# A graph and expert kernel: the count loop moved inside a branch, and one expert's loads moved behind a gather

## The chip, the core and the metric

The kernel runs on one NeuronCore of a Trainium2 chip. The metric is the time of one execution in microseconds on that core, the median over several executions. Lower is better.

## The reference

A block of a graph network followed by a mixture of experts, on 1,250 nodes of 512 features and 20,000 edges sorted by destination.

```python
x = x + gnn(layernorm(x), edges, W1, b1, W2, b2)
#   twice: h = x @ W;  out[d] = sum over edges s->d and the self loop of
#   h[s] * rsqrt(deg[s]) * rsqrt(deg[d]);  + b;  relu between the two
x = x + ffn(layernorm(x), router_w, router_b, fc1_w, fc1_b, fc2_w, fc2_b)
#   logits over 8 experts, the two best per row, softmax weights of these two;
#   each expert: (silu(h1) * h2) @ fc2.T + b, with h1, h2 the halves of x @ fc1.T + b
```

## The kernel before, in words

The program is written by hand for five engines, each with its own instruction stream; semaphores order them. Nothing is scheduled by a tool, so the order of the code is the order of work.

**Graph part.** The edges become a dense table of counts, C[source, destination] (1,280 x 1,280, tile `CT`), so that each aggregation is a product with that table. TensorE (`pe`) first forms h = x @ W1 for seven row tiles (L480, with the transposes of L462), then runs the **count loop**: for each of 20 blocks of 64 destinations, a loop on registers (`pe.Fori`) over the groups of edges that the block touches, whose bounds are loaded from the tile `rng_i` for four blocks at a time (L355). In each round VectorE makes four one-hot tiles `hot` (L1000) and TensorE makes two products of 320 columns with each (L575), into two PSUM banks. After each block two closing products (L579, L580) end the sums, and ScalarE copies the banks into `CT` (L755). The first six blocks also carry what is left of x @ W1.

**The branch on the counts' form.** `many_i` is one number, 1 if some node has a degree over 4,000, which never happens with these inputs. `either(large, products)` emits an If with the products on full float32 counts (`CTx`) and an Else with the same products on the faster float32r form (`CT`); the Else is what runs. TensorE has two: round `aggregate1` (L613, 12 tiles of 20 products each, hi and lo parts of h; behind the first tile stand 10 products that spread 1/sqrt(degree), L597) and round `aggregate2` (L648). Between them stands h1 @ W2 (L633). Before the first of the two, TensorE loads `many_i` into a register (L591) and waits until all 20 blocks are copied (`ct_made`).

**Expert part.** Rows are sorted by expert through DRAM. The table of row numbers comes out of TensorE (L683); VectorE writes `next_i` (L1129), and GpSimd gathers 128 rows of `expert_inputs` into `xg` by an indirect DMA (L1277, `load_x`). TensorE turns them (L1317) and starts on the first expert: products in three parts (L1337) on weight chunks of 1 MB, whose upper and lower halves ScalarE (L135, L1391) and VectorE (L139, L1442) make. An expert has six chunks; nine places hold them (`RING`), so three chunks of the second expert can be in before the first ends. SyncE (`sp`) issues all plain loads, in the order of its code:

```python
sp.wait_ge(out_stored, 16 * NT)
load_bias(0)
load_bias(1)
for c in range(RING - CH):
    load_chunk(1, c)
sp.wait_ge(table_made, 1)
```

`load_bias(e)` is a 1 MB load spread over the partitions (L1231) and one of 256 KB (L1234); `load_chunk` is L1238. `x_loaded` counts the gathers.

Of the kernel before, what the change touches and what calls it, by code (L numbers as in the profile page):

```python
# [26 lines left out]
P = 128  # L27
# [3 lines left out]
NT = -(-N // P)  # L31
NP = NT * P
TAIL = N - (NT - 1) * P
EG = 4
GE = -(-EDGES // (EG * P))
ET = EG * GE
LAST = -(-EDGES // P)
B = 64
NB = NP // B
HOTW = NT * B  # L40
# [4 lines left out]
ACT_HOT = 72  # L45
ACT_BATCH = 8
DVE_PARTS = 5
PE_EARLY = 7
KD = D // P
# [121 lines left out]
def graph_block(nc, outer, env):  # L171
# [20 lines left out]
    stat_s = at("stat_s", [P, ET, P], BF16, 0)  # L192
# [33 lines left out]
    hot = at("hot", [P, EG, HOTW], BF16, HOT_AT)  # L226
# [27 lines left out]
    eye_b = sb("eye_b", [P, P], BF16)  # L254
    zero_b = sb("zero_b", [P, 1], BF16)
    many = sb("many", [P, 1], F32)
    many_b = sb("many_b", [P, 1], BF16)
    many_i = sb("many_i", [1, 1], I32)
# [10 lines left out]
    ones_b = sb("ones_b", [P, P], BF16)  # L269
# [25 lines left out]
    pool_made = sem("pool_made")  # L295
# [11 lines left out]
    ranges_made = sem("ranges_made")  # L307
    apart_made = sem("apart_made")
    stat_act = sem("stat_act")
    stat_dve = sem("stat_dve")  # L310
# [6 lines left out]
    h_ps = sem("h_ps")  # L317
    hot_made = [sem(f"hot_made{j}") for j in range(EG)]
    hot_free = [sem(f"hot_free{j}") for j in range(EG)]
    counts_ps = sem("counts_ps")  # L320
    ct_made = sem("ct_made")
# [5 lines left out]
    many_found = sem("many_found")  # L327
    hhi_made = sem("hhi_made")
# [25 lines left out]
    def block_bounds(engine, b):  # L354
        _, v = nc.values_load_multi_w_load_instructions(  # L355
            rng_i[0:1, b:b + 4, :].rearrange("p b q -> p (b q)"), engines=[engine], min_val=0, max_val=LAST,
            bass_reorder=False,
            skip_runtime_bounds_check_because="no edge lies in a group from LAST on")
        return [(nc.s_assert_within(v[2 * q], 0, LAST - 1, skip_runtime_bounds_check_because="under the end"),
                 v[2 * q + 1]) for q in range(4)]  # L360
# [90 lines left out]
    def _(pe):  # L451

        def either(large, products):
# [3 lines left out]
            with pe.Else():  # L457
                products(CT, lambda part: part)

        def transposes(t, of, to):  # L460
            for k in range(KD):
                tr = pe.transpose(to[:, k * P:(k + 1) * P], of[:, k * P:(k + 1) * P], ident[:, :])  # L462
            return tr

        def turn_x(t):
            pe.wait_ge(xn_made, t + 1)
            if t >= 2:
                pe.wait_ge(xnT_made, t - 1)
            transposes(t, xn[:, t % 2, :], bank(6 + t % 2)).then_inc(xnT_ps, 1)

        def h_quarter(t, k):
            if k == 0:
                if t == 0:
                    pe.wait_ge(w1_in, 16)
                pe.wait_ge(xnT_made, t + 1)
                free = [s for s in range(t) if H_BANKS[s] == H_BANKS[t]]
                if free:
                    pe.wait_ge(hhi_made, free[-1] + 1)
                    pe.wait_ge(hlo_made, free[-1] + 1)
            return pe.matmul(bank(H_BANKS[t]), xnT[:, t % 2, k, :], Wg[:, k, :],  # L480
                             start=(k == 0), stop=(k == KD - 1))
# [53 lines left out]
            turn_x(t)  # L535


        n_hot = pe.alloc_register("pe_hot")
        pe.reg_mov(n_hot, 0)
        pe.wait_ge(ranges_made, 1)  # L540
        pe.wait_ge(many_found, 1)
        pe.wait_ge(stat_act, ACT_HOT // ACT_BATCH)
        pe.wait_ge(stat_dve, DVE_PARTS)
        pe.wait_ge(hhi_made, 2)
        pe.wait_ge(hlo_made, 2)
        pe.wait_ge(pool_made, 18)
        for j in range(EG):
            pe.sem_inc(hot_free[j], 1)

        for b in range(NB):  # L550
            if b % 4 == 0:
                bounds = block_bounds(mybir.EngineType.PE, b)
            first, last = bounds[b % 4]

            left, right = bank(2 * (b % 2)), bank(2 * (b % 2) + 1)
            if b == 1:
                pe.wait_ge(hhi_made, PE_EARLY - 1)
                pe.wait_ge(hlo_made, PE_EARLY - 1)
            if b >= 2:
                pe.wait_ge(ct_made, b - 1)  # L560
            t, r = b * B // P, b % (P // B)
            own, other = (left, right) if t < NT // 2 else (right, left)
            at_own = t % (NT // 2) * B

            pe.matmul(own[:, at_own:at_own + B], eye_b[:, :], eye_b[:, r * B:(r + 1) * B],
                      start=True, stop=False, skip_group_check=True)
            pe.matmul(other[:, 0:1], eye_b[:, :], zero_b[:, :], start=True, stop=False, skip_group_check=True)
            with pe.Fori(first, last, EG) as i:
                pe.reg_add(n_hot, n_hot, 1)
                for j in range(EG):  # L570

                    pe.wait_ge(hot_made[j], n_hot)
                    of_source = stat_s[:, j:ET, :][:, bass.ds(i, 1), :].rearrange("p a n -> p (a n)")
                    for o, half in ((left, 0), (right, 1)):
                        mm = pe.matmul(o[:, 0:HOTW // 2], of_source,  # L575
                                       hot[:, j, half * HOTW // 2:(half + 1) * HOTW // 2],
                                       start=False, stop=False, skip_group_check=True)
                    mm.then_inc(hot_free[j], 1)
            pe.matmul(left[:, 0:1], eye_b[:, :], zero_b[:, :], start=False, stop=True, skip_group_check=True)  # L579
            pe.matmul(right[:, 0:1], eye_b[:, :], zero_b[:, :], start=False, stop=True,  # L580
                      skip_group_check=True).then_inc(counts_ps, 1)
            late = PE_EARLY + b // 2
            if late < NT:
                for k in range(KD // 2):
                    mm = h_quarter(late, KD // 2 * (b % 2) + k)
                if b % 2 == 1:
                    mm.then_inc(h_ps, 1)
                elif late + 2 < NT:
                    turn_x(late + 2)

        large = pe.value_load(many_i[0:1, 0:1], min_val=0, max_val=1)  # L591

        def spread_dis():

# [2 lines left out]
                pe.matmul(flat[:, t * P:(t + 1) * P], ones_f[:, :], diag[:, t % 8, :],  # L597
                          start=(t % 4 == 0), stop=True, skip_group_check=True).then_inc(disbc_ps, 1)

        pe.wait_ge(ct_made, NB)  # L600

        def aggregate1(counts, view):

            n = 0
            for lo, hi in GROUPS:
                for j in range(KD):
                    if n >= 2:
                        pe.wait_ge(agg1_scaled, n - 1)
                    for i in range(2 * NT):
                        k, part = i % NT, (hhi, hlo)[i // NT]  # L610
                        if n == 0:
                            pe.wait_ge((hhi_made, hlo_made)[i // NT], k + 1)
                        mm = pe.matmul(bank(3 + n % 2)[:, 0:hi - lo], view(part[:, k, j * P:(j + 1) * P]),  # L613
                                       counts[:, k, lo:hi], start=(i == 0), stop=(i == 2 * NT - 1))
                    mm.then_inc(agg1_ps, 1)
                    if n == 0:
                        spread_dis()
                    n += 1
# [517 lines left out]
def expert_block(nc, outer, env):  # L1136
# [91 lines left out]
    @program("sync")  # L1228
    def _(sp):
        def load_bias(e):  # L1230
            sp.dma_start(bias[e % 2][:, :, :, :].rearrange("p q g n -> p (q g n)"),  # L1231
                         fc1b[e:e + 1, :].rearrange("a n -> (a n)").partition_broadcast(P))\
              .then_inc(bias_in[e % 2], 16)
            sp.dma_start(bias2[:, e % 3, :], fc2b[e:e + 1, :].rearrange("a n -> (a n)").partition_broadcast(P))\  # L1234
              .then_inc(bias_in[e % 2], 16)

        def load_chunk(e, c):
            sp.dma_start(loaded(e, c), wall[e * CH + c, :, :]).then_inc(slots_in[place(e, c)], 16)  # L1238


        sp.wait_ge(agg2_ps, NT)
        sp.wait_ge(out_stored, 16 * NT)
        load_bias(0)
        load_bias(1)
        for c in range(RING - CH):
            load_chunk(1, c)
        sp.wait_ge(table_made, 1)
        for e in range(EX - 1):
            last = sp.value_load(gstart[0:1, e + 1:e + 2], min_val=1, max_val=MAXT)
            for c in range(CH):  # L1250

                if c < 4:
                    sp.wait_ge(fc1_ps, 4 * last + c)
                elif c == 4:
                    sp.wait_ge(half_ps, last)
                else:
                    sp.wait_ge(y_ps, last + 1)
                sp.sem_inc(tick, 1)
                n = CH * e + c + RING
                if n < CH * EX:  # L1260
                    load_chunk(n // CH, n % CH)
            if e + 2 < EX:
                sp.wait_ge(bias_free, e + 1)
                load_bias(e + 2)
# [290 lines left out]
```

## Time and profile before

| | us |
|---|---|
| median of 3 runs | 766.72 (765.62 to 767.67) |
| profiled execution, its own time | 768.93 |
| its span | 767.2 |
| mean granted TensorE clock | 0.963 of full speed |
| TensorE busy | 699.3 (91% of the span) |
| VectorE busy | 480.1 (63%) |
| ScalarE busy | 269.7 (35%) |
| share of TensorE in the chain that ended last | 79% |

The profile gives the busy time of each engine, the chain of work that ended last (followed back from the last instruction to what released it), a timeline of instructions, and the granted clock of TensorE and the busy share of the 16 DMA engines in any stretch. "issue" in the chain is time in which an engine waited for nothing that the profile shows. PE is TensorE, PEld its weight loads, DVE VectorE, ACT ScalarE, POOL GpSimd, SP SyncE; q behind a name is that engine's sequencer. Matmul ends are modelled.

### The profile page before, as it was taken

To read this page: it belongs to the slowest core of one execution; us is meant where nothing else is said; L and a number is where in the kernel's file an instruction comes from. 1 tells how busy PE (TensorE), PEld (TensorE's weight loads), DVE (VectorE), ACT (ScalarE), POOL (GpSimd) and SP (SyncE) were. 2 spreads that over 40 slices of the span, in tenths; PEclk is the share of its full clock that TensorE was granted. 3 is DMA by queue.
4 is the path that set the end of the run, shared out by engine and by line. 5 is a ranking of instruction groups with operands and counts; after the bars stand their busy time and mean duration, and the time that the engine had idled before them with its cause. 6 is when DMAs were issued, how large, how long until landed. Compare 5 with 4: busy or idle time off the path is not lost.

```text
span 767.2 us, 10781 instructions
## 1 busy us (share of the span) xinstructions
PE 699.3 (91%) x3555; PEld 538.0 (70%) x3555; DVE 480.1 (63%) x959; ACT 269.7 (35%) x381; POOL 101.3 (13%) x83
## 2 busy tenths in 40 slices
PE   3876999979999994499999999999999999999993
PEld 1533545568988884387887887887878787888882
DVE  6778878814326787475468468477778685365442
ACT  5465112223421226042144244245555552141121
POOL 3000000000000000212121122122222232111111
PEclk9988999989999997599999999999999999999997
DMA  6000001000006623612291491676675842242111
GB/s 239 1 1 0 0 1 56 0 3 1 1 0 225 243 83 114 266 28 35 69 375 28 129 338 27 202 252 242 211 266 188 306 147 41 51 169 43 28 28 28
DMA packets 22969, 85.64 MB, mean 112 GB/s; under 512 B 4458, under 2 KB 4714, under 8 KB 15760
## 3 DMA queue, kind: packets, MB, share of 16 engines
q1 hardware_dynamic: 17216, 71.62, 24.8%
q0 software_dynamic: 5712, 13.48, 9.2%
q8 instruction: 25, 0.41, 0.2%
q14 instruction: 16, 0.13, 0.1%
HBM read 72.85 MB, written 12.24 MB: 111 GB/s over the span
## 4 chain that ended last, share of the span: by engine, by line
PE 79%; DVE 9%; ACT 5%; issue 4%; DMA 1%; DVEq 0%; POOL 0%; ACTq 0%; SPq 0%; POOLq 0%
PE ps L1337 41%; PE ps L575 8%; PE ps L613 6%; PE ps L648 6%; PE ps L480 6%; PE ps L1317 5%; DVE wlo L1442 5%; PE ps L633 4%; ACT whi L1391 2%; PE ps L462 1%; DMA xg<-expert_inputs,next_i 1%; DVE ysb L1430 1%; DVE a L1457 1%; ACT xnT L707 1%; ACT apart L697 1%
## 5 line engine op out<-in xcount | busy, mean ns | idle before, releaser
L1337 PE MATMUL ps<-whi,xlo 128*128 128x512 f32 x384 | 106.2, 398 | 0.0
L1337 PE MATMUL ps<-whi,xhi 128*128 128x512 f32 x384 | 104.1, 393 | 0.7 <-ACT xhi L1386 0.7
L1442 DVE TENSOR_TENSOR wlo<-raw,whi 128x2048 fp32r<-128x2048 f32 x45 | 101.6, 2285 | 2.8 <-ACT whi L1391 2.8
L1337 PE MATMUL ps<-wlo,xhi 128*128 128x512 f32 x384 | 103.3, 391 | 0.0
L1399 ACT ACTIVATE ahi<-ps 128x512 fp32r<-128x512 f32 x48 | 28.8, 599 | 167.0 <-PE ps L1317 167.0
L1337 PEld LDWEIGHTS ps<-whi,xhi 128*128 128x128 f32 x384 | 72.5, 189 | 16.7 <-ACT xhi L1386 1.1
L1337 PEld LDWEIGHTS ps<-wlo,xhi 128*128 128x128 f32 x384 | 72.4, 189 | 15.6
L1337 PEld LDWEIGHTS ps<-whi,xlo 128*128 128x128 f32 x384 | 70.9, 190 | 13.8
L1277 POOL DMA_INDIRECT xg<-expert_inputs,next_i x26 | 40.9, 1572 | 277.7 <-DVE next_i L1437 258.9
L1391 ACT ACTIVATE whi<-raw 128x2048 fp32r<-128x2048 f32 x42 | 77.2, 1906 | 0.0
L1000 DVE TENSOR_SCALAR hot<-iota,key 128x640 bf16<-128x640 f16 x208 | 66.7, 381 | 16.2 <-PE ps L575 12.1
L575 PE MATMUL ps<-hot,stat_s 128*128 128x320 bf16 x416 | 67.3, 309 | 3.3 <-issue 0.8
L1270 POOL DMA_INDIRECT out<-ysb,row_i x25 | 53.0, 2120 | 88.8 <-ACT ysb L1382 88.8
L1461 DVE TENSOR_TENSOR alo<-ps,ahi 128x512 fp32r<-128x512 f32 x48 | 33.1, 690 | 49.4 <-ACT ahi L1399 49.4
L1337 PE MATMUL ps<-whi,alo 128*128 128x512 f32 x192 | 58.6, 406 | 0.0
L575 PEld LDWEIGHTS ps<-hot,stat_s 128*128 x416 | 34.6, 100 | 30.5 <-issue 18.2
L1448 DVE TENSOR_TENSOR t<-ps,bias 128x512 f32<-128x512 f32 x48 | 33.0, 688 | 34.7 <-PE ps L1337 34.6
L1337 PE MATMUL ps<-whi,ahi 128*128 128x512 f32 x192 | 54.6, 406 | 0.0
L1453 DVE TENSOR_TENSOR a<-ps,bias 128x512 f32<-128x512 f32 x48 | 33.0, 689 | 31.1 <-PE ps L1337 31.1
L1337 PE MATMUL ps<-wlo,ahi 128*128 128x512 f32 x192 | 52.4, 394 | 0.0
L480 PE MATMUL ps<-Wg,xnT 128*128 128x512 f32 x80 | 43.7, 690 | 6.9 <-ACT xnT L707 4.2
L1337 PEld LDWEIGHTS ps<-whi,alo 128*128 128x128 f32 x192 | 36.3, 189 | 7.6
(206 smaller groups left out, 901.3 us busy)
## 6 DMA issues: line engine op xcount, KB each, us to landing
raw<-in_wall SPq DMA_DIRECT2D x48, 1024.0 KB, 6.0
bias<-in_fc1b SPq DMA_DIRECT2D x8, 1024.0 KB, 7.9
xres<-in_x SPq DMA_DIRECT2D x3, 768.0 KB, 6.4
expert_inputs<-xn SPq DMA_DIRECT2D x9, 256.0 KB, 2.1
out<-xres SPq DMA_DIRECT2D x9, 256.0 KB
Wg<-in_W SPq DMA_DIRECT2D x2, 1024.0 KB, 7.9
bias<-in_fc2b SPq DMA_DIRECT2D x8, 256.0 KB, 8.9
xg<-expert_inputs,next_i POOLq DMA_INDIRECT x26, 5.3
```

The costliest lines, as they stand in the source:

```text
L480: return pe.matmul(bank(H_BANKS[t]), xnT[:, t % 2, k, :], Wg[:, k, :], start=(k == 0), stop=(k == KD - 1))
L575: mm = pe.matmul(o[:, 0:HOTW // 2], of_source, hot[:, j, half * HOTW // 2:(half + 1) * HOTW // 2], start=False, stop=False, skip_group_che ...
L613: mm = pe.matmul(bank(3 + n % 2)[:, 0:hi - lo], view(part[:, k, j * P:(j + 1) * P]), counts[:, k, lo:hi], start=(i == 0), stop=(i == 2 * N ...
L648: mm = pe.matmul(bank(3 + m % 2), counts[:, k, m * P:(m + 1) * P], view(part[:, k, :]), start=(i == 0), stop=(i == 2 * NT - 1))
L1000: v.tensor_scalar(hot[:, j, :], iota[:, :], key[:, j:ET][:, bass.ds(i, 1)], float(-HOTW * b), ALU.subtract, ALU.is_equal).then_inc(hot_mad ...
L1270: pool.indirect_dma_start(out, bass.IndirectOffsetOnAxis(row_i[:, :], 0), ysb[:, :], None, compute_op=ALU.add).then_inc(y_added, 16)
L1277: pool.indirect_dma_start(xg[:, :], None, rows_dram, bass.IndirectOffsetOnAxis(next_i[:, :], 0)).then_inc(x_loaded, 16)
L1317: tr = pe.transpose(to[:, k * P:(k + 1) * P], of[:, k * P:(k + 1) * P], ident[:, :])
L1337: mm = pe.matmul(o, l[:, k, :], w(e, c)[:, k, :], start=start and n == 0, stop=stop and n == len(steps) - 1)
L1391: act.activation(whi_flat(place(e, c)), loaded(e, c), ACT.Copy).then_inc(hi_act, 1)
L1442: v.tensor_tensor(wlo_flat(place(e, c)), loaded(e, c), whi_flat(place(e, c)), ALU.subtract)\
L1461: v.tensor_tensor(alo[:, q, :, :].rearrange("p k n -> p (k n)"), bank(4 + q), ahi[:, q, :, :].rearrange("p k n -> p (k n)"), ALU.subtract)\
```

## The change

Three edits.

1. On TensorE the load of `many_i` and the wait for it move ahead of the count loop, and the loop itself, as the function `count_edges`, moves inside `aggregate1`, and so inside both arms of the branch. The code of the loop thus stands twice in the stream.
2. Behind the loop and ahead of the wait for `ct_made`, a new function `turn_over` issues 16 products of 128 columns (bfloat16) into PSUM bank 7, whose result nobody reads.
3. On SyncE `load_chunk(1, 0..2)` waits for the first gather (`x_loaded`), and `load_bias(1)` moves behind these chunks.

```diff
+        def turn_over(b, n):
+            for _ in range(n):
+                pe.matmul(bank(b)[:, 0:P], eye_b[:, :], ones_b[:, :], start=True, stop=True)
...
+        pe.wait_ge(many_found, 1)
+        large = pe.value_load(many_i[0:1, 0:1], min_val=0, max_val=1)
+
         n_hot = pe.alloc_register("pe_hot")
-        pe.reg_mov(n_hot, 0)
-        pe.wait_ge(ranges_made, 1)
-        pe.wait_ge(many_found, 1)
...
-        large = pe.value_load(many_i[0:1, 0:1], min_val=0, max_val=1)
+        def count_edges():
+            pe.reg_mov(n_hot, 0)
+            pe.wait_ge(ranges_made, 1)
...
-        pe.wait_ge(ct_made, NB)
-
         def aggregate1(counts, view):
+            count_edges()
+            turn_over(7, 16)
+            pe.wait_ge(ct_made, NB)
...
         load_bias(0)
-        load_bias(1)
+
+        sp.wait_ge(x_loaded, 16)
         for c in range(RING - CH):
             load_chunk(1, c)
+        load_bias(1)
         sp.wait_ge(table_made, 1)
```

The other engines' streams are the same but for line numbers, nine or eleven higher behind the edits (L613 is now L622, L1238 is L1247, L1277 is L1286).

**Where the branch stands.** TensorE at the end of its work on x @ W1 and the start of the count loop, before (`rng_i` holds the bounds):

```order
L480 MATMUL ps<-Wg,xnT 128x512 x4
L462 MATMUL ps<-ident,xn 128x128 x8
L355 TENSOR_LOAD rng_i
L565 MATMUL ps<-eye_b 128x64
L567 MATMUL ps<-zero_b,eye_b 128x1
L568 UNCONDITIONAL_BRANCH
```

The same place now:

```order
L485 MATMUL ps<-Wg,xnT 128x512 x4
L467 MATMUL ps<-ident,xn 128x128 x8
L544 TENSOR_LOAD many_i
L544 ISA x2
L455 COMPARE_AND_BRANCH
L355 TENSOR_LOAD rng_i
L573 MATMUL ps<-eye_b 128x64
L575 MATMUL ps<-zero_b,eye_b 128x1
```

The load of `many_i` and the branch now come ahead of the loop; what follows them here is the arm that does not run, 359 rows of it, and the jump goes over these to a second copy of the loop.

**The end of the count loop.** TensorE from the closing products of the last block on, before:

```order
L579 MATMUL ps<-zero_b,eye_b 128x1
L580 MATMUL ps<-zero_b,eye_b 128x1
L591 TENSOR_LOAD many_i
L591 ISA x2
L455 COMPARE_AND_BRANCH
L613 MATMUL ps<-CTx,hhi 128x512 x10
L613 MATMUL ps<-CTx,hlo 128x512 x10
```

Now, in the arm that runs:

```order
L587 MATMUL ps<-zero_b,eye_b 128x1
L588 MATMUL ps<-zero_b,eye_b 128x1
L463 MATMUL ps<-ones_b,eye_b 128x128 x16
L622 MATMUL ps<-CT,hhi 128x512 x10
L622 MATMUL ps<-CT,hlo 128x512 x10
L603 MATMUL ps<-diag,ones_f 128x128 x10
```

No load and no jump is left between the loop and the first aggregation; the 16 products of `turn_over` stand there instead.

**SyncE's loads at the start of the expert part.** Before (the bias tiles are `bias0`, `bias1` and `bias2`; `raw` 56 to 58 are places 6 to 8):

```order
L397 DMA expert_inputs<-cw 98x8
L1231 DMA bias_115<-in_fc1b 128x2048
L1234 DMA bias_117<-in_fc2b 128x512
L1231 DMA bias_116<-in_fc1b 128x2048
L1234 DMA bias_117<-in_fc2b 128x512
L1238 DMA raw_56<-in_wall 128x2048
L1238 DMA raw_57<-in_wall 128x2048
L1238 DMA raw_58<-in_wall 128x2048
L1249 TENSOR_LOAD gstart
```

Now:

```order
L397 DMA expert_inputs<-cw 98x8
L1240 DMA bias_115<-in_fc1b 128x2048
L1243 DMA bias_117<-in_fc2b 128x512
L1247 DMA raw_56<-in_wall 128x2048
L1247 DMA raw_57<-in_wall 128x2048
L1247 DMA raw_58<-in_wall 128x2048
L1240 DMA bias_116<-in_fc1b 128x2048
L1243 DMA bias_117<-in_fc2b 128x512
L1260 TENSOR_LOAD gstart
```

The second expert's bias is now behind its chunks, and the first of the three chunks carries the new wait.

## Rows read from the trace of the kernel before

**Rows 1.** Chain of waits in order of time: start us, us, what

```profile
153.34 0.71 ACT CT L755
154.05 4.10 issue
158.15 7.56 PE ps L613 x20
165.71 2.23 PE ps L597 x20
...
236.54 13.86 PE ps L648 x60
...
256.65 4.66 PE ps L648 x20
...
309.28 8.22 DMA xg<-expert_inputs,next_i
```

**Rows 2.** Instruction fetches among the DMAs, 153.5 to 158.15: queue, packets, MB, share

```profile
q8 instruction: 2, 0.03, 3.4%
```

**Rows 3.** Windows, 154 to 164: us, busy by engine, clock, DMA share, GB/s

```profile
154.00:157.00 3.00, 0.00 (x0) 0.00 (x0) 1.66 (x8) 0.04 (x1) 0.00 (x0) 1.00 0.05 11
157.00:158.10 1.10, 0.00 (x0) 0.00 (x0) 0.00 (x0) 0.00 (x0) 0.00 (x0) 0.56 0.00 0
160.00:164.00 4.00, 4.00 (x11) 3.10 (x10) 0.00 (x0) 0.00 (x0) 0.00 (x0) 0.50 0.00 0
```

**Rows 4.** Timeline at the loop's end: start us, us, instruction

```profile
153.14 0.16 PE L580 MATMUL ps<-zero_b,eye_b 128*128 128x1 bf16 x1
```

**Rows 5.** Timeline at the loop's start: start us, us, instruction, idle before

```profile
62.58 1.04 PE L462 MATMUL ps<-ident,xn 128*128 128x128 f32 x8
66.75 1.06 ACT L700 ACTIVATE stat_s<-apart 128x1024 bf16<-128x1024 f16 x1
69.34 0.21 PE L565 MATMUL ps<-eye_b 128*128 128x64 bf16 x1 [5.73 <-issue]
```

**Rows 6.** The tile many_i: duration ns min/median/max, start us

```profile
L591 PEldq TENSOR_LOAD <-many_i x1: 308/308/308, 153.1 to 153.1; - x1
```

**Rows 7.** Timeline: nine bfloat16 products of 72 columns

```profile
298.83 0.51 PE L676 MATMUL ps<-mem_b,ones_b 128*128 128x72 bf16 x9
```

**Rows 8.** Page, costliest groups: the count loop's products (416 in rounds of 8)

```profile
L575 PE MATMUL ps<-hot,stat_s 128*128 128x320 bf16 x416 | 67.3, 309 | 3.3 <-issue 0.8
```

**Rows 9.** Instruction fetches, 231 to 237, around the second branch

```profile
q8 instruction: 2, 0.03, 2.1%
```

**Rows 10.** Timeline around the first gather and the first expert

```profile
301.90 0.36 SPq L1231 DMA_DIRECT2D bias<-in_fc1b  x1
308.39 2.29 DVE L139 TENSOR_TENSOR wlo<-raw,whi 128x2048 fp32r<-128x2048 f32 x1
309.28 2.32 POOL L1277 DMA_INDIRECT xg<-expert_inputs,next_i  x1 [10.13 <-issue]
337.00 0.60 PE L1317 MATMUL ps<-ident,xg 128*128 128x128 f32 x4
338.13 5.52 ACT L1391 ACTIVATE whi<-raw 128x2048 fp32r<-128x2048 f32 x3
```

**Rows 11.** Windows, 312 to 322, the same columns as rows 3

```profile
312.00:318.00 6.00, 0.46 (x2) 0.46 (x3) 0.23 (x2) 0.00 (x0) 0.00 (x0) 0.50 1.02 429
320.00:322.00 2.00, 1.74 (x4) 1.45 (x5) 0.93 (x2) 0.21 (x1) 0.96 (x1) 0.50 0.02 6
```

**Rows 12.** DMA issues, 301 to 303 and 296 to 330: engine op xcount, KB each, us to landing

```profile
bias<-in_fc2b SPq DMA_DIRECT2D x1, 256.0 KB, 6.1
...
raw<-in_wall SPq DMA_DIRECT2D x3, 1024.0 KB, 14.2
```

**Rows 13.** The gather issued at 340.3: its issue's ns, and us to its landing

```profile
L1277 POOL DMA_INDIRECT xg<-expert_inputs,next_i x1: 2966/2966/2966, 340.3 to 340.3; - x1
DMA to landing us min/median/max: 5.4/5.4/5.4
```

More of the change, by code:

```diff
@@ L535, in _ @@
             turn_x(t)
+        pe.wait_ge(many_found, 1)
+        large = pe.value_load(many_i[0:1, 0:1], min_val=0, max_val=1)
         n_hot = pe.alloc_register("pe_hot")
-        pe.reg_mov(n_hot, 0)
-        pe.wait_ge(ranges_made, 1)
-        pe.wait_ge(many_found, 1)
[L542 to L589, printed above, removed]
@@ L591, in _ @@
-        large = pe.value_load(many_i[0:1, 0:1], min_val=0, max_val=1)
+        def count_edges():
+            pe.reg_mov(n_hot, 0)
+            pe.wait_ge(ranges_made, 1)
+            pe.wait_ge(stat_act, ACT_HOT // ACT_BATCH)
+            pe.wait_ge(stat_dve, DVE_PARTS)
+            pe.wait_ge(hhi_made, 2)
+            pe.wait_ge(hlo_made, 2)
+            pe.wait_ge(pool_made, 18)
+            for j in range(EG):
+                pe.sem_inc(hot_free[j], 1)
+            for b in range(NB):
+                if b % 4 == 0:
+                    bounds = block_bounds(mybir.EngineType.PE, b)
+                first, last = bounds[b % 4]
+                left, right = bank(2 * (b % 2)), bank(2 * (b % 2) + 1)
+                if b == 1:
+                    pe.wait_ge(hhi_made, PE_EARLY - 1)
+                    pe.wait_ge(hlo_made, PE_EARLY - 1)
+                if b >= 2:
+                    pe.wait_ge(ct_made, b - 1)
+                t, r = b * B // P, b % (P // B)
+                own, other = (left, right) if t < NT // 2 else (right, left)
+                at_own = t % (NT // 2) * B
+                pe.matmul(own[:, at_own:at_own + B], eye_b[:, :], eye_b[:, r * B:(r + 1) * B],
+                          start=True, stop=False, skip_group_check=True)
+                pe.matmul(other[:, 0:1], eye_b[:, :], zero_b[:, :], start=True, stop=False, skip_group_check=True)
+                with pe.Fori(first, last, EG) as i:
+                    pe.reg_add(n_hot, n_hot, 1)
+                    for j in range(EG):
+                        pe.wait_ge(hot_made[j], n_hot)
+                        of_source = stat_s[:, j:ET, :][:, bass.ds(i, 1), :].rearrange("p a n -> p (a n)")
+                        for o, half in ((left, 0), (right, 1)):
+                            mm = pe.matmul(o[:, 0:HOTW // 2], of_source,
+                                           hot[:, j, half * HOTW // 2:(half + 1) * HOTW // 2],
+                                           start=False, stop=False, skip_group_check=True)
+                        mm.then_inc(hot_free[j], 1)
+                pe.matmul(left[:, 0:1], eye_b[:, :], zero_b[:, :], start=False, stop=True, skip_group_check=True)
+                pe.matmul(right[:, 0:1], eye_b[:, :], zero_b[:, :], start=False, stop=True,
+                          skip_group_check=True).then_inc(counts_ps, 1)
+                late = PE_EARLY + b // 2
+                if late < NT:
+                    for k in range(KD // 2):
+                        mm = h_quarter(late, KD // 2 * (b % 2) + k)
+                    if b % 2 == 1:
+                        mm.then_inc(h_ps, 1)
+                    elif late + 2 < NT:
+                        turn_x(late + 2)
```

## The prediction

> **What bounds the kernel.** The chain of waits is TensorE's for 79% of the span, so I went along it and looked for places where TensorE does not compute. Two are large, and the change touches both.
>
> The first is between the count loop and the first aggregation. The last copy of the counts ends at 154.05, then stand 4.10 us of issue, then 20 products in 7.56 us, where the same number takes 4.66 us later [rows 1]. In these 4.10 us two instruction fetches of 16 KB run and nothing else on that queue [rows 2]: TensorE has jumped over the arm that does not run and waits for code. The granted clock is 1.00 until 157, and falls to 0.50, that is 1.2 instead of 2.4 GHz, shortly after; it is still 0.50 to 164 [rows 3]. So the gap is paid twice, as idle time and as slow products.
>
> The second is the first gather of the expert part: 8.22 us in the chain from its issue to its landing [rows 1]. TensorE and VectorE have nothing to do meanwhile, and the 16 DMA engines are full (share 1.02, 429 GB/s) until 318, then almost idle (0.02) from 320 [rows 11]. The traffic is the second expert's bias and three chunks, wanted much later: ScalarE reads the first of these chunks at 338.13 [rows 10].
>
> **The branch moved ahead of the loop.** Removed behind the loop: one load of `many_i` (0.31 us) [rows 6] and the jump. The load ran before the last copy had ended, so only the 4.10 us count. After the change TensorE follows L580, issued at 153.14 [rows 4], with 16 products of 128 columns. The trace has no such product. Nine of 72 columns at the half clock take 0.51 us, 0.057 each [rows 7]; 20 float32 ones of 128 columns 2.23 us, 0.11 each [rows 1]. That bounds the 16 at 0.9 and 1.8 us. I take 0.06 each, near the lower end, because they are bfloat16 and run at the full clock: 1.0 us. They end at about 154.15, 0.1 us after the copy, and the wait for `ct_made` is then open. The first aggregation starts at 154.15 instead of 158.15: **-4.0 us** (bounds -4.1 and -3.2). By the Trainium skill (TensorE: Matmul & The Clock Gate, section "Wait — 56ns, not 53.3ns?") a warm 128-column product starts every 55.6 ns, which would end the 16 at 154.05 and make the term -4.1; no run here shows it yet.
>
> **The clock.** TensorE now has no gap there: loop, 16 products, aggregation. The clock was 1.00 right up to the gap and fell only some 3.8 us into it [rows 3, 4], so I expect it to stay: 7.56 becomes 4.66 us, **-2.9 us** (bounds -2.9 and 0).
>
> **What the same jump costs in its new place.** TensorE's last work before the loop ends at 63.62; it then waits for ScalarE's last `stat_s`, which ends at 67.81, and starts at 69.34 [rows 5]. `many_i` is long made there, since the matching flag is set before the first `lower_h`. The cover is 67.81 - 63.62 = 4.2 us; load and jump need 0.31 + 4.10 = 4.4 us. Left over: **+0.2 us**. If the sequencer reaches the load while TensorE still works, nothing is left; if it must fetch again behind the load of the bounds, or every wait that stands ahead of the loop is now passed late, up to +1.5. A gain is excluded, since ScalarE sets the start. VectorE's first one-hots wait for TensorE's signal at this place, and move with it. Once that cover is gone the jump costs its whole 4.1 us.
>
> The second branch, before `aggregate2`, has its code at another place now. Today it costs nothing visible: the 60 products of L648 follow at once at 236.54 [rows 1], while two fetches run between 231 and 237 [rows 9], hidden because the sequencer is ahead of the array. With other borders of the code blocks it may come up to about 2 us later, or not; I take 0.
>
> **SyncE's loads.** The first bias stays in front: its last part lands 6.1 us after its issue [rows 12], at about 308.4, before the gather's descriptors are out. The gather is issued at 309.28 and its issue takes 2.32 us, beside VectorE's L139, which is unchanged [rows 10]. A gather at 340.3 with an equally long issue (2.97 us), with no bulk load beside it, lands 5.4 us after its start, 2.4 behind the end of its issue [rows 13]. So the first now lands at 309.28 + 2.32 + 2.4 = 314.0 instead of 317.5: **-3.5 us** (bounds 0, if something other than the loads holds it, and -4.0). All of it is on the chain: TensorE's turn, ScalarE's copy and the first product follow, each waiting for the one before.
>
> What the wait delays is behind it on SyncE: three chunks, the second bias, then loads that wait for the first expert's products anyway. The chunks start at 314 instead of 304 and took 14.2 us each behind the biases [rows 12], so they are in by 329 at the latest; ScalarE wants them at 338.13 - 3.5 = 334.6 [rows 10]. Slack 6 us. The second gather, issued 2 to 3 us behind the first's landing, now shares the DMA engines with them, as the first did; at 8.2 us it lands by 326, and TensorE turns its rows at 337.0 - 3.5 [rows 10]. What is late next in the expert part is thus unchanged, the chain of issue, gather, transposes and copy.
>
> **Sum.** -4.0 - 2.9 + 0.2 - 3.5 = **-10.2 us**. The profiled execution took 768.93 us, so it would take 758.7. The median of the runs was 766.72, 2.2 lower, and 10.2 less is **756.5 us**. A measurement of this kernel can tell about 0.3%, 2.3 us, from no change.
>
> **Rivals.**
> - *The clock falls anyway* (8%). For it: 16 short products are light work. Against: at the end of the loop the clock is 1.00, and the 16 products close the gap. Time: 756.5 + 2.9 = 759.4.
> - *The jump isn't covered before the loop* (12%). For it: cover and cost differ by 0.2 us only. Against: the first is waiting time in full view. Time: 757 to 760.6.
> - *The gather isn't held by the loads* (12%), but by its own 128 rows; then nothing comes of the third edit. For it: no gather at this place has been seen without the loads. Against: the one at 340.3 [rows 13]. Time: 760.0.
> - *Slower: the loop fetches its code again and again* (3%). Two fetches of 16 KB stand in the 4.10 us stall [rows 1, 2]. If a round of the loop in its new place straddled a border of code blocks, and TensorE kept no older block behind a jump, each jump back there would cost up to 4.1 us. Three such rounds, 12.3 us, eat the 10.2 gained; the loop has 416 / 8 = 52 rounds in 20 blocks [rows 8], and with one block of four rounds hit the time would be 756.5 + 16.4 = 772.9. Against: the loop's instructions are the same as before, in an unrolled stretch of the same length, and there all idle time before the 416 products is 3.3 us [rows 8]. The Trainium skill (Runtime: NRT & Kernel Launch, Instruction fetch mechanics) says that a taken branch to a target outside the two code pages held must fetch it first; the trace agrees at the first branch, with its two fetches.
> - *Two small gains only*, by several of these at once (3%): 764.5 to 766.7, no change that can be told.
>
> **Numbers.** The forecast itself has 62%, with a range of 755 to 758.3 from the 0.8 us of the 16 products, 1.5 around the loop's start and some 0.5 of the gather. Reaching to the single rivals gives 754.3 to 760.2, which leaves out about 2 in 10. Faster 0.94, same 0.03, slower 0.03: only the fourth rival is slower.
>
> **What the profile will show.** Right, if the 4.10 us of issue behind the last copy are gone and the first aggregation starts within 0.3 us of it; if the clock reads 1.00 throughout from there and its 20 products take 4.7 us; if two instruction fetches stand between 63 and 68 and the loop starts by 69.6; if the gather lands 4.7 us after its start and the second expert's chunks are in before ScalarE asks. Wrong, if the loop starts after 70.5, if 0.50 shows behind it, if TensorE idles inside the loop, or if the landing stays over 7 us.

## The result, and the profile after

| | before | after |
|---|---|---|
| median, us | 767.19 (4 runs) | 757.0 (4 runs, 756.03 to 759.09) |
| profiled execution | 768.93 | 756.51 |
| its span | 767.2 | 754.5 |
| mean granted clock | 0.963 | 0.972 |

The ratio of the times is 0.9864, with a 95% interval of 0.9838 to 0.9891: 10.2 us less in the medians. The median before is of the three runs given above and a fourth, of 768.99. The two profiled executions differ by 12.4 us, 2.2 more than that; where these come from is told below.

The chain of waits of the changed kernel (start us, us, what) at the places of [rows 1]:

```profile
149.52 0.92 PE ps L463 x16
150.43 4.74 PE ps L622 x20
...
226.04 13.90 PE ps L657 x60
...
299.65 4.66 DMA xg<-expert_inputs,next_i
304.36 1.98 PE ps L1328 x8
307.07 11.75 PE ps L1348 x40
```

The 4.10 us of issue are gone, the first 20 products take 4.74 instead of 7.56 us, and the gather lands after 4.66 instead of 8.22. The timeline at the loop's end, to set beside [rows 4]:

```profile
149.36 0.16 PE L588 MATMUL ps<-zero_b,eye_b 128*128 128x1 bf16 x1
...
149.38 1.05 PE L463 MATMUL ps<-ones_b,eye_b 128*128 128x128 bf16 x16
149.57 0.70 ACT L764 ACTIVATE CT<-ps 128x640 fp32r<-128x640 f32 x1 [0.61 <-PE ps L588]
...
150.33 2.58 PE L622 MATMUL ps<-CT,hhi 128*128 128x512 f32 x10
```

From the last closing product to the first of the aggregation it is 0.97 us, where it was 5.01 (153.14 to 158.15). The copy ends at 150.27; the 16 products, 0.06 us each, are over at 150.43, 0.16 us behind it. The windows (us, busy by engine, granted clock, DMA share, GB/s) show no fall of the clock there:

```profile
150.00:155.00 5.00, 5.00 (x28) 4.12 (x26) 1.66 (x8) 0.27 (x1) 0.00 (x0) 1.00 0.01 3
155.00:165.00 10.00, 10.00 (x56) 8.63 (x55) 4.20 (x6) 5.82 (x6) 0.00 (x0) 1.00 0.00 1
```

The start of the count loop, beside [rows 5, 6], first the timeline and then the tile `many_i`:

```profile
64.49 1.06 ACT L709 ACTIVATE stat_s<-apart 128x1024 bf16<-128x1024 f16 x1
...
66.81 0.21 PE L573 MATMUL ps<-eye_b 128*128 128x64 bf16 x1 [5.45 <-ACT hhi L721]
```

```profile
L544 PEldq TENSOR_LOAD <-many_i x1: 489/489/489, 58.4 to 58.4; - x1
```

The load runs at 58.4, two us before TensorE's last transposes: its sequencer is that far ahead. Two instruction fetches of 16 KB run between 60 and 65, where there was none, and the loop starts 1.26 us behind the last `stat_s`, where it was 1.53. The jump is there, and nobody waits for it.

DMA issues from 299 to 330 (engine op xcount, KB each, us to landing), for the traffic that was moved:

```profile
raw<-in_wall SPq DMA_DIRECT2D x3, 1024.0 KB, 6.9
bias<-in_fc1b SPq DMA_DIRECT2D x1, 1024.0 KB, 11.8
bias<-in_fc2b SPq DMA_DIRECT2D x1, 256.0 KB, 13.1
```

The chunks are issued at 304.3 and are in long before ScalarE's L1402 at 325.4; that instruction still stands right behind the copy of the second tile's rows, as before. The second gather pays for the move: issued at 307.1, beside the chunks, it lands after 6.8 us, where the one of before, issued at 320.3 when they were in, took 3.4. The chain does not wait for it.

**The 2.2 us too many** lie outside what the change moves. The chain before, ahead of the loop:

```profile
14.62 6.64 PE ps L480 x8
...
38.17 5.13 PE ps L480 x8
```

and after:

```profile
14.92 5.51 PE ps L485 x8
...
37.34 3.70 PE ps L485 x8
```

These are the same products, and they alone differ by 2.6 us. For the second group the granted clock shows why: it read 0.50 from 38 to 41 before, and 1.00 from 37 to 42 after. For the first it reads 1.00 in both profiles, so the cause of that 1.1 us stays open. The loop is 1.25 us shorter, and here the clock was low for less long. The windows at its start, before and then after:

```profile
68.30:75.20 6.90, 5.75 (x23) 3.29 (x24) 4.53 (x13) 0.57 (x1) 0.00 (x0) 0.51 0.00 0
66.30:69.80 3.50, 2.89 (x13) 1.67 (x14) 2.07 (x7) 0.30 (x1) 0.00 (x0) 0.52 0.00 0
```

The moved loop is not the reason for this: from its first product to its last closing one the loop took 82.6 us in experiment 5, where it stands in its old place, and 83.8 in experiment 2, where it is moved. Two places count the other way: the expert part's first 40 products are 0.5 us longer in the changed kernel's profile, the router's last 16 (L670) 1.3.

### The profile page after: what moved, and what is told of

Same layout as the page of the kernel before. It is cut to its first block, busy times and chain, and to the rows that moved or that the text cites. A ratio compares the mean times of both kernels' runs of the same rounds, so it can differ in the third digit from the quotient of the medians.

```text
span 754.5 us, 10813 instructions
## 1 busy us (share of the span) xinstructions
PE 695.9 (92%) x3571; PEld 537.8 (71%) x3571; DVE 479.9 (64%) x959; ACT 269.7 (36%) x381; POOL 101.1 (13%) x83
## 4 chain that ended last, share of the span: by engine, by line
PE 80%; DVE 9%; ACT 5%; issue 4%; DMA 1%; DVEq 0%; POOL 0%; ACTq 0%; SPq 0%; POOLq 0%
PE ps L1348 42%; PE ps L583 8%; PE ps L657 6%; PE ps L622 6%; PE ps L485 5%; PE ps L1328 5%; DVE wlo L1453 5%; PE ps L642 4%; ACT whi L1402 2%; PE ps L467 1%; PE ps L670 1%; DVE ysb L1441 1%; ACT xnT L716 1%; DVE a L1468 1%; ACT apart L706 1%
## 5 line engine op out<-in xcount | busy, mean ns | idle before, releaser
L1402 ACT ACTIVATE whi<-raw 128x2048 fp32r<-128x2048 f32 x42 | 77.2, 1905 | 0.0
L1009 DVE TENSOR_SCALAR hot<-iota,key 128x640 bf16<-128x640 f16 x208 | 66.5, 382 | 14.9 <-PE ps L583 10.7
L485 PE MATMUL ps<-Wg,xnT 128*128 128x512 f32 x80 | 41.2, 656 | 6.9 <-ACT xnT L716 4.2
```

Source lines behind the costliest of these rows:

```text
L1009: v.tensor_scalar(hot[:, j, :], iota[:, :], key[:, j:ET][:, bass.ds(i, 1)], float(-HOTW * b), ALU.subtract, ALU.is_equal).then_inc(hot_mad ...
L1402: act.activation(whi_flat(place(e, c)), loaded(e, c), ACT.Copy).then_inc(hi_act, 1)
```

## The experiments

Each time stands as the ratio to the kernel before, run on the same chip in the same group, with its 95% interval; the medians of before were 766.6 to 766.9.

**1. The loads' edit alone.**

```diff
         load_bias(0)
-        load_bias(1)
+        sp.wait_ge(x_loaded, 16)
         for c in range(RING - CH):
             load_chunk(1, c)
+        load_bias(1)
```

> The kernel before with the loads' edit alone: the second expert's three chunks wait for the first gather and its bias stands behind them. Theory (the first gather shares the DMA engines with these loads, and only that is paid): landing 4.7 us after the gather's start instead of 8.2, the jump's 4.1 us and the slow products behind it unchanged, time 3.5 us less, ratio 0.9954. Rival (the gather is held by its own 128 rows, and the shorter landing seen with the whole change comes from the other edits' shift in time): landing still about 8 us, ratio 1.000.

Measured: 763.77, ratio 0.996 (0.9938 to 0.9982). Its chain of waits:

```profile
153.03 4.22 issue
157.25 7.55 PE ps L613 x20
...
308.30 4.75 DMA xg<-expert_inputs,next_i
```

The landing is the theory's, the jump and the slow products are as before, and the interval holds the 0.9954 expected. The gain is the gather's and needs no other edit.

**2. The branch's edit alone** (the change with the loads in their old order), and once more.

> The whole change without the loads' edit. Theory (jump and clock add up and owe nothing to the loads): the gap between L588 and L622 is 1.0 us, the first 20 aggregation products take 4.7 us, the gather lands after 8.2 us, and the time is 6.7 us under the kernel before, ratio 0.9913. Rival (most of the 12.4 us between the two profiled executions belongs to the branch, whose edit also speeds the work on x @ W1 and the count loop): 9 us or more less, ratio 0.988 or lower, with the start of the loop 2 us earlier in this profile too.

> The branch's edit without the loads' edit, once more, since its first profile shows 1.5 us of idle TensorE ahead of the second branch's arm (L657), which the profile of the whole change, with the same code on TensorE, doesn't. Theory (whether the second jump is hidden hangs on how soon the next block of code was asked for, and varies from execution to execution): the gap may be 0 or 1.5 us, the median 761 to 763, again 1.5 us short of the 6.7 expected. Rival (it was chance of one group of runs): no gap, ratio 0.9913.

Measured: 0.9931 (0.9905 to 0.9957) and 0.9926 (0.9904 to 0.9947), medians 761.81 and 760.92. Both intervals hold the 0.9913 of the sum, but both middles are 1.0 to 1.4 us short of it. TensorE's timeline of the first at the second branch:

```profile
226.11 0.84 PE L642 MATMUL ps<-Wlo,h1hi 128*128 128x512 f32 x3
228.49 0.73 PE L657 MATMUL ps<-hhi,CT 128*128 128x512 f32 x2 [1.53 <-ACT hhi L801]
```

Here the second jump shows, with 1.5 us; in the second profile the gap is 0.3, in the whole change's 0. Ahead of it, from 219 to 224, the changed kernel's profile has two instruction fetches and this one has none; from 224 to 228 it has two:

```profile
q8 instruction: 2, 0.03, 5.6%
```

So it looks as if some executions ask for the next block of code late, together with the jump's, and TensorE's queue runs dry before both are there; the rows show the fetches and the gap, not which fetch ended it. TensorE's stream is the same in these kernels; what makes the sequencer ask sooner or later was not settled. Whether this accounts for the missing 1.0 to 1.4 us isn't either.

**3. The change without `turn_over`.**

```diff
             count_edges()
-            turn_over(7, 16)
             pe.wait_ge(ct_made, NB)
```

> The whole change without the 16 products whose result nobody reads. Theory (the clock falls only behind a gap of several us; what remains here is 0.9 us of waiting for the last copy): the first aggregation starts 0.1 us earlier, the clock stays at 1.00, its first 20 products take 4.7 us, time as with the whole change, ratio to the kernel before 0.986 to 0.987. Rival (the 16 products are what keeps the clock up): 0.50 shows behind the last copy, the 20 products take up to 7.6 us, ratio 0.990.

Measured: 757.5, ratio 0.9868 (0.9839 to 0.9897). Its chain:

```profile
150.72 0.71 ACT CT L763
151.43 0.04 issue
151.47 4.85 PE ps L621 x20
```

TensorE idles 0.8 us and the clock stays up all the same: it reads 1.00 in the 5 us behind. The aggregation starts 0.97 us behind the last closing product, exactly as with the 16 products. They do nothing that can be measured.

**4. The first branch's unused arm empty, nothing moved.**

```diff
             with pe.If(large != 0):
-                products(CTx, lambda part: part.bitcast(F32))
+                if products is not aggregate1:
+                    products(CTx, lambda part: part.bitcast(F32))
...
-        either(large, aggregate1)
+        either(large, aggregate1, aggregate1)
```

> The kernel before with the first branch's float32 arm left empty, which never runs with these inputs; nothing is moved. Theory (the 4.1 us are the fetch of code that lies beyond the 260 products of that arm): the jump is near, the idle time behind the last copy falls from 4.1 us to under 1 us, the clock stays up, the first 20 products take 4.7 us, time about 6.5 us less, ratio 0.9915. Rival (the load of the number, the branch itself or the wait behind a semaphore costs it, wherever the target lies): 4 us of issue remain and the ratio is 1.000.

Measured: 762.15, ratio 0.9926 (0.99 to 0.9952). Its chain:

```profile
150.58 0.71 ACT CT L756
151.29 0.32 issue
151.61 4.85 PE ps L614 x20
```

and TensorE's timeline at the second branch:

```profile
228.88 1.42 PE L649 MATMUL ps<-hhi,CT 128*128 128x512 f32 x5 [1.61 <-ACT hhi L793]
```

The load, the wait and the branch stand where they stood; only the distance is less, and 4.10 us become 0.32. The cost is the far target's. The Trainium skill (Runtime: NRT & Kernel Launch, Instruction fetch mechanics) says that a taken branch whose target lies outside the two code pages held has to fetch it before execution goes on; these rows agree, 4.10 us with the far target and 0.32 with the near one. The ratio is 0.8 us short of the 0.9915 expected, which lies in the interval, and here too the second branch, now at another place in the code, shows 1.6 us.

**5. Filling the gap instead of moving the jump.**

```diff
...
+        turn_over(7, 30)
         large = pe.value_load(many_i[0:1, 0:1], min_val=0, max_val=1)
+        turn_over(7, 30)
```

> The kernel before with nothing moved: 60 products of 128 columns are issued behind the count loop and ahead of the far jump, 30 on either side of the load of many_i, so that TensorE has some 3.4 us of work queued while its sequencer fetches code. Theory (the 4.1 us gap costs twice, as idle time and through the clock): the first aggregation still starts 4.1 us behind the last copy, but its first 20 products take 4.7 us instead of 7.6; 2.9 us less, ratio 0.9962. Rival (the sequencer cannot run ahead of 60 products, so the jump comes only when they are nearly done): the start is up to 3 us later still, ratio 1.000 or above. A second rival (such filling work doesn't hold the clock): 0.50 shows, ratio 1.000.

Measured: 767.81, ratio 1.0003 (0.9984 to 1.0021). The theory failed: there is no gain. The sign of the first rival shows, a later start, and that of the second too, the clock at 0.50. Its chain:

```profile
150.00 3.37 PE ps L462 x60
153.37 2.83 issue
156.20 7.72 PE ps L619 x20
```

its instruction fetches, 153.7 to 156.2:

```profile
q8 instruction: 1, 0.02, 2.3%
```

and the windows:

```profile
153.00:155.00 2.00, 0.37 (x7) 0.20 (x4) 0.00 (x0) 0.00 (x0) 0.00 (x0) 1.00 0.03 8
155.00:156.20 1.20, 0.00 (x1) 0.01 (x1) 0.00 (x0) 0.00 (x0) 0.00 (x0) 0.75 0.00 0
```

The last fetch before the start comes only when the 60 products are over, and the aggregation starts 1.3 us later behind the last closing product (L584) than before. The idle time shrank to 2.83 us, and the clock fell in it nevertheless. In this profile the work put ahead of the jump held the jump back.

**6. The second bias ahead of the wait.**

```diff
         load_bias(0)
+        load_bias(1)
         sp.wait_ge(x_loaded, 16)
...
-        load_bias(1)
```

> The whole change with the second expert's bias (1.25 MB) put back ahead of the wait, so that only the three chunks wait. Theory (the queue's loads go in order, and what is in front of the gather holds it as long as it lasts): both biases are done some 3 us after the first, at about 7 us behind the first issue, near the end of the gather's own issue; landing 4.7 to 5.7 us after its start, time at most 1 us over the whole change. Rival (any load in flight slows the gather, whatever its size): landing at 7 us or more, 2.5 us over the whole change.

Measured: 758.43, ratio 0.9881 (0.9845 to 0.9918); the landing:

```profile
303.87 4.81 DMA xg<-expert_inputs,next_i
```

4.81 us against 4.66: the bias's place is worth 0.15 us. What held the gather are the three chunks, 3 MB; this is read from one profile, as the times (758.43 here, 757.0 to 757.5 for the change) lie within the scatter.

**7 and 8. Products of 128 columns ahead of the first gather's rows**, 44 and then 80, into the bank that the next transposes overwrite:

```diff
+        for _ in range(80):
+            pe.matmul(bank(Y)[:, 0:P], eye_b[:, :], ones_b[:, :], start=True, stop=True)
         pe.wait_ge(x_loaded, 16)
         transposes(bank(Y), xg).then_inc(y_ps, 1)
```

> The whole change and, ahead of TensorE's wait for the first gathered rows, 44 products of 128 columns into the bank that the next transposes overwrite. Theory (behind the gather TensorE pays for the low clock as it did behind the first branch): they end ahead of the landing, the clock is back at 1.00 when the first expert starts, the 8 transposes take 1.1 us instead of 1.97 and the first 40 products 9.5 instead of 11.75; 2 to 3 us less than the whole change, ratio to the kernel before 0.983. Rival (what follows is paced by ScalarE's and VectorE's copies and not by the products, or 44 products are too little work for the clock): less than 0.7 us gained.

> The whole change with 80 instead of 44 products of 128 columns ahead of the wait for the first gathered rows. With 44 the clock rose at 302.2, TensorE ran dry at 302.7, and the clock fell again at 305.6. Theory (the products have to last until the rows are there): 0.11 us each until the clock rises, then 0.06 each, they end within 0.5 us of the landing, the clock stays up, the first 40 products of the first expert take 9.5 us instead of 11.8; 2.5 to 3.5 us less than the changed kernel, ratio to before 0.983. Rival (they last longer than the gather, or the clock falls anyway): up to 1 us more than the changed kernel, or no difference.

Measured: 44 gave 756.57, ratio 0.9858 (0.9825 to 0.9891), no difference from the change that can be told; 80 gave **753.75, ratio 0.9827 (0.9805 to 0.9848)**, beside 757.5 of the changed kernel in the same group, 3.7 us less. The windows with 44:

```profile
304.00:306.00 2.00, 1.10 (x8) 0.86 (x8) 0.23 (x2) 0.13 (x1) 0.00 (x0) 0.91 0.28 35
306.00:312.00 6.00, 5.48 (x13) 4.33 (x14) 3.58 (x3) 1.19 (x2) 2.44 (x2) 0.50 0.95 392
```

and the chain with 80:

```profile
299.69 7.10 PE ps L1337 x80
306.79 0.89 PE ps L1332 x8
...
308.42 9.38 PE ps L1354 x40
```

With 44 the clock is at 1.00 when the rows land, and is back at 0.50 by the end of the transposes: these take 1.11 us instead of 1.98, but the first 40 products 12.14. With 80 it rises at 305.1 and stays: the eight transposes take 0.89 instead of 1.98 us and the first 40 products 9.38 instead of 12.11 in the changed kernel's second profile. The second branch showed 1.3 us of idle TensorE in this profile. The 80 last 0.8 us longer than the gather, landed at 306.0, so some fewer may be better still; that was not tried.

**9. The same ahead of the count loop.**

```diff
+        pe.wait_ge(pool_made, 18)
+        turn_over(0, 28)
         large = pe.value_load(many_i[0:1, 0:1], min_val=0, max_val=1)
...
         def count_edges():
+            turn_over(0, 24)
```

> The whole change and products of 128 columns in TensorE's wait ahead of the count loop: 28 ahead of the load of many_i and the jump, 24 behind it. Theory (the loop starts at 0.50 in every profile so far and stays there for 3.4 to 6.8 us): the clock stays at 1.00 and the first rounds of the loop are quicker, 1.5 to 2.5 us less than the whole change. Rival (the first rounds wait for VectorE's one-hots, or the products delay the jump): no gain, or up to 1 us more.

Measured: 758.26, ratio 0.9877 (0.9845 to 0.9908), no gain over the change. Its chain:

```profile
61.63 1.56 PE ps L463 x28
63.19 3.11 issue
66.31 2.68 PE ps L463 x24
```

and the windows, the jump's first and then that of the 24 products:

```profile
63.00:66.30 3.30, 0.19 (x4) 0.02 (x1) 2.34 (x3) 3.27 (x9) 0.00 (x0) 1.00 0.02 5
66.30:69.80 3.50, 3.50 (x30) 3.15 (x31) 1.33 (x5) 0.58 (x2) 0.00 (x0) 0.51 0.02 5
```

The rival came true, in that the products delay the jump. The load of `many_i` now runs at 62.0 instead of 58.4, and the jump's 3.11 us stand behind the 28 products. The clock still reads 1.00 in them and about 0.50 from their end on, so that the 24 products take 0.11 us each. The loop starts at 68.78, 2.96 us behind the last `stat_s`, where it was 1.26. Now the jump is on TensorE's path, which the change had kept it off.

**10. The changed kernel with both unused arms empty.**

```diff
             with pe.If(large != 0):
-                products(CTx, lambda part: part.bitcast(F32))
+                pass
```

> The changed kernel with both float32 arms left empty, which never run with these inputs, so that no jump of TensorE's graph part is far. Theory (the first jump is free in its new place, the second has up to 1.5 us that show in some executions): the loop starts 1.2 to 1.3 us behind the last stat_s as in the changed kernel, no gap ahead of L657; time as the changed kernel or up to 1 us less. Rival (the moved jump still costs TensorE time ahead of the loop): the loop starts over 0.3 us sooner behind the last stat_s, and the time is that much less.

Measured: 757.01, ratio 0.9865 (0.9841 to 0.9888). Its chain at the start of the loop:

```profile
64.71 1.06 ACT stat_s L709
65.78 1.25 issue
```

1.25 us behind the last `stat_s`, as with the far jump (1.26), and no instruction fetch between 58 and 68. The distance of the moved jump costs nothing; load and branch are still there, and their own part isn't separated.

**11. The changed kernel again.**

> The changed kernel once more, beside the others of this group. Theory (the jump, the clock behind it and the gather add up to 10.2 us, and what else differed between the two profiled executions is the clock at places that the change doesn't touch): the gap behind the last copy, the 4.7 us of the first 20 products and the landing after 4.7 us come back to 0.1 us, the start of the count loop and the first 40 products of the expert part scatter by up to 3 us; ratio 0.985 to 0.988. Rival (the extra 2.5 us of the profiled execution are an effect of the change): they come back too.

Measured: 757.5, ratio 0.9876 (0.9852 to 0.9899). Its chain:

```profile
151.03 4.72 PE ps L622 x20
...
299.90 4.65 DMA xg<-expert_inputs,next_i
...
307.32 12.11 PE ps L1348 x40
```

What the change makes comes back to 0.02 us; the first 40 products of the expert part differ by 0.36.

## Why the prediction was right, and where it wasn't

- **The gap behind the loop**, -4.0: 5.01 became 0.97 us, -4.0. That the distance of the target costs it, and not the load or the branch, is shown by experiment 4.
- **The clock behind it**, -2.9: 7.56 became 4.74, -2.8. The forecast gave the 16 products as what closes the gap. Experiment 3 shows that they aren't needed: 0.8 us of idleness leaves the clock where it is. The term was right; this reason for it was one too many.
- **The jump in its new place**, +0.2, with "a gain is excluded": this step missed, in size and in sign. The prediction took the cover from the end of TensorE's last work. The load ran at 58.4, 3 us before that work ended, so that there were 7.1 us to the end of `stat_s` instead of 4.2; the prediction had named this case ("nothing is left") but not counted on it. Experiment 10 shows that the distance of the jump costs nothing there. That the loop started 0.27 us sooner behind `stat_s` isn't chance: it is 1.25 to 1.26 us in every profile with the branch moved and nothing put ahead of it, and 1.53 to 1.64 in the four with the branch in its old place. Some 0.17 of it lies in the first load of the bounds (L355), 0.79 us before and at most 0.61 in the changed kernel; why it is quicker stays open.
- **The second branch**, taken as 0, up to 2 feared: 0 in the changed kernel's two profiles, but 1.3 to 1.6 us in three of the experiments' profiles (2, 4 and the 80 products), and 0.3 in the repeat of 2. The fear was right in kind and size.
- **The gather**, -3.5: 8.22 became 4.66, -3.6. Experiment 1 has it alone, 6 says that it is the chunks. Chunks and bias were in time, and so was the second gather, after 6.8 us where 8.2 were allowed for.
- **The sum**, -10.2 to 756.5: measured 757.0, and 10.2 less than before in the medians. That the two agree to the tenth is luck: the steps as the profiles show them, -4.0, -2.8, -0.3 and -3.6, come to -10.7, and the interval of the ratio spans 2 us to either side. The parts tried apart give 0.996 x 0.993 = 0.989, within their intervals, but 2 us short of the whole change; the gap at the second branch in experiment 2 may be part of that, which isn't shown.
- **The rivals.** The clock didn't fall, the jump was covered, the gather was held by the loads. The loop did not fetch its code again: 82.5 us from L573 to L588 against 83.8 before, with two fetches of the same queue from 69.5 to 149 in either profile.

## What to carry to other kernels

A jump over much code cost TensorE 4.1 us here, and the clock that fell in it nearly 3 more. Look for the branch's fetches in the DMA records, and put the branch where its engine waits anyway. Filling work ahead of the jump delayed it in both places where it was tried. Bulk loads that nobody needs soon belong behind a small transfer that somebody waits for. Where TensorE had to wait for several us and dense work followed, products that lasted until the wait ended were worth more than their price here; those that stopped 2 us short of it brought nothing that could be told.

## What was not expected of the hardware

- The clock fell in 2.83 us of idleness behind 60 short products (experiment 5), and stayed at 1.00 through 0.8 us (experiment 3) and through the 1.53 us at the second branch (experiment 2).
- With the same stream on TensorE, a second far jump showed 0, 0.3 or 1.5 us from one profile to the next. The changed kernel's two profiles, with no gap, had fetched two blocks of code from 219 to 224, the one with 1.5 us none.
- The start of the count loop lay 2.5 us apart in two profiles, 0.27 of it by the change and most of the rest by how long the same products took ahead of it; a comparison of two single traces would have given the change 2.2 us too much.
